# Expert weights loaded into their low-part tiles, rows of ones by small transfers, output stored in eight pieces

### What does this kernel compute?

```python
def ffn(x):                       # 8 experts, F = 176, top 2
    probs = softmax(x @ gate_w.T)
    top_w, sel = top_k(probs, 2);  top_w = top_w / sum(top_w)
    h = silu(x @ w_gate[e]) * (x @ w_up[e])
    return sum over the two chosen e of top_w * (h @ w_down[e])

x = x + 0.5 * ffn(layernorm(x))
x = x + attention(layernorm(x), Wq, Wk, Wv, Wo)     # rope, causal softmax
x = x + 0.5 * ffn(layernorm(x))
```

### What does the change do?

In each feed-forward phase the raw expert weights are loaded straight into `gu_lo` and `dn_lo` (read as plain float32); POOL casts them into the high part and subtracts in place. There is no raw buffer to wait for any more, so SP's wait on `w_parts` is gone, and each expert has semaphores of its own. Experts from 2 on stand behind every fourth xn store instead of every fifth. Other buffers in `v_sb` move to lower addresses.

The rows of ones in `st_k` are written by eight transfers of 8 KB on SP's queue from a small tile of ones (32 x 128 bf16) that POOL sets; they stand behind the first two loads of `yb`. DVE's four memsets are gone.

The output is stored in eight pieces of four tiles (512 KB) from ACT's queue, each when its tiles are mixed; SP keeps the loads only.

```diff
--- before.py
+++ after.py
@@ -186,8 +186,6 @@
         gu_lo = sb("gu_lo", [P, E, KD, 2 * F], F32R)
         dn_hi = sb("dn_hi", [FH, E, 2, D], F32R)
         dn_lo = sb("dn_lo", [FH, E, 2, D], F32R)
-        gu_raw = carve(P, 2, KD, 2 * F)
-        dn_raw = carve(FH, 2, 2, D)
 
         stats = sb("stats", [P, 8, 6])
         mv = sb("mv", [P, 8, 2])
@@ -268,8 +266,8 @@
         ps_total = ps_gu[0][:, 0:E * NT].rearrange("p (e t) -> p e t", e=E)
         ps_owner = ps_y[1][:, 0:2 * SLOT_TILES]
 
-        gu_in = [sem(f"gu_in{i}") for i in range(2)]
-        dn_in = [sem(f"dn_in{i}") for i in range(2)]
+        gu_in = [sem(f"gu_in{e}") for e in range(E)]
+        dn_in = [sem(f"dn_in{e}") for e in range(E)]
         w_parts, w_own = sem("w_parts"), sem("w_own")
         stats_own, moments = sem("stats_own"), sem("moments")
         lgT_ready, lg_ready, count_ready = sem("lgT_ready"), sem("lg_ready"), sem("count_ready")
@@ -310,19 +308,19 @@
         def _(sp):
 
             def load_weights(e):
-                if e >= 2:
-                    sp.wait_ge(w_parts, 2 * (e - 1))
-                sp.dma_start(gu_raw[:, e % 2, :, 0:F], gu_src(w_gate, e)).then_inc(gu_in[e % 2], 16)
-                sp.dma_start(gu_raw[:, e % 2, :, F:2 * F], gu_src(w_up, e)).then_inc(gu_in[e % 2], 16)
-                sp.dma_start(dn_raw[:, e % 2, :, :], w_down[e, :, :].rearrange("(c p) d -> p c d", p=FH)).then_inc(dn_in[e % 2], 16)
+
+                raw = gu_lo[:, e, :, :].bitcast(F32)
+                sp.dma_start(raw[:, :, 0:F], gu_src(w_gate, e)).then_inc(gu_in[e], 16)
+                sp.dma_start(raw[:, :, F:2 * F], gu_src(w_up, e)).then_inc(gu_in[e], 16)
+                sp.dma_start(dn_lo[:, e, :, :].bitcast(F32), w_down[e, :, :].rearrange("(c p) d -> p c d", p=FH)).then_inc(dn_in[e], 16)
 
             load_weights(0)
             load_weights(1)
             for t in range(NT):
                 sp.wait_ge(xn_ready, t + 1)
                 sp.dma_start(xn_dram[t * P:(t + 1) * P, :], xn[:, t % 8, :]).then_inc(xn_stored[t % 8], 16)
-                if t % 5 == 4 and t // 5 + 2 < E:
-                    load_weights(t // 5 + 2)
+                if t % 4 == 3 and t // 4 + 2 < E:
+                    load_weights(t // 4 + 2)
 
             for q in range(DEEP):
                 sp.wait_ge(scattered[q], 16 * len(range(q, SLOT_TILES, DEEP)))
@@ -332,25 +330,20 @@
                     sp.dma_start(yb[:, t % 8, :, :].rearrange("p c d -> p (c d)"),
                                  y_dram[t * P * TOPK:(t + 1) * P * TOPK, :].rearrange("(p c) d -> p (c d)", c=TOPK)
                                  ).then_inc(y_in[t % 8], 16)
-                for q in range(4):
-                    sp.wait_ge(mixed, 8 + 8 * (q + 1))
-                    sp.dma_start(out[q * 8 * P:(q + 1) * 8 * P, :].rearrange("(t p) d -> p t d", p=P),
-                                 x_sb[:, 8 * q:8 * q + 8, :]).then_inc(out_stored, 16)
-                sp.wait_ge(out_stored, 64)
+                sp.wait_ge(out_stored, 16 * (NT // 4))
 
         @block.gpsimd
         def _(pool):
             own = Own(pool, w_own)
             norm_factors(pool, own, minus_half, rstd, nmr, moments)
             for e in range(E):
-                pool.wait_ge(gu_in[e % 2], 32 * (e // 2 + 1))
-                own.then_wait(pool.tensor_copy(gu_hi[:, e, :, :], gu_raw[:, e % 2, :, :]))
-                pool.tensor_tensor(gu_lo[:, e, :, :], gu_raw[:, e % 2, :, :], gu_hi[:, e, :, :].bitcast(F32),
-                                   ALU.subtract).then_inc(w_parts, 1)
-                pool.wait_ge(dn_in[e % 2], 16 * (e // 2 + 1))
-                own.then_wait(pool.tensor_copy(dn_hi[:, e, :, :], dn_raw[:, e % 2, :, :]))
-                pool.tensor_tensor(dn_lo[:, e, :, :], dn_raw[:, e % 2, :, :], dn_hi[:, e, :, :].bitcast(F32),
-                                   ALU.subtract).then_inc(w_parts, 1)
+                gu_raw, dn_raw = gu_lo[:, e, :, :].bitcast(F32), dn_lo[:, e, :, :].bitcast(F32)
+                pool.wait_ge(gu_in[e], 32)
+                own.then_wait(pool.tensor_copy(gu_hi[:, e, :, :], gu_raw))
+                pool.tensor_tensor(gu_lo[:, e, :, :], gu_raw, gu_hi[:, e, :, :].bitcast(F32), ALU.subtract).then_inc(w_parts, 1)
+                pool.wait_ge(dn_in[e], 16)
+                own.then_wait(pool.tensor_copy(dn_hi[:, e, :, :], dn_raw))
+                pool.tensor_tensor(dn_lo[:, e, :, :], dn_raw, dn_hi[:, e, :, :].bitcast(F32), ALU.subtract).then_inc(w_parts, 1)
             for u in range(8):
                 pool.wait_ge(xn_stored[u], 16 * (NT // 8))
             pool.wait_ge(xn_turned, NT)
@@ -588,6 +581,11 @@
             x_high(0, 0)
             x_high(1, 1)
             expert_steps(act, steps)
+            if out is not None:
+                for q in range(NT // 4):
+                    act.wait_ge(mixed, 8 + 4 * (q + 1))
+                    act.dma_start(out[q * 4 * P:(q + 1) * 4 * P, :].rearrange("(t p) d -> p t d", p=P),
+                                  x_sb[:, 4 * q:4 * q + 4, :]).then_inc(out_stored, 16)
 
         @block.tensor
         def _(pe):
@@ -791,16 +789,23 @@
         self.qk_dram = qk_dram
         self.q = [sb(f"q{i}", [ROWS, HG, S]) for i in range(RING)]
         self.k = [sb(f"k{i}", [ROWS, HG, S]) for i in range(RING)]
-        self.filled = sems.new("st_filled")
+        self.one = ctx.enter_context(nc.sbuf_tensor("st_one", [HG * TB, P], BF16))
+        self.one_ready, self.filled = sems.new("st_one_ready"), sems.new("st_filled")
         self.loaded = [sems.new(f"st_loaded{i}") for i in range(RING)]
         self.stored = [sems.new(f"st_stored{u}") for u in range(RTS)]
         self.rT_hi, self.rT_mid, self.rT_lo = (
             ctx.enter_context(nc.sbuf_tensor(f"st_rT_{part}", [P, RTS, 2 * KD, 2 * P], BF16)) for part in ("hi", "mid", "lo"))
 
-    def fill(self, dve):
-
+    def ones(self, pool):
+
+        pool.memset(self.one[:], 1.0).then_inc(self.one_ready, 1)
+
+    def fill(self, sp):
+
+        sp.wait_ge(self.one_ready, 1)
         for k in self.k:
-            dve.memset(k[MAX_ROW:ROWS, :, :].rearrange("p h s -> p (h s)"), 1.0).then_inc(self.filled, 1)
+            for part in range(2):
+                sp.dma_start(self.row(k, part), self.one[:]).then_inc(self.filled, 16)
 
     def row(self, stack, part):
 
@@ -910,6 +915,7 @@
 
             for t in range(2):
                 load_y(t)
+            stacks.fill(sp)
             tiles(sp, step)
             store(NT // 2 - 1)
             load_stacks(4 * len(RUNS) - 1)
@@ -918,6 +924,7 @@
         def _(pool):
             own = Own(pool, pool_own)
             own.then_wait(pool.memset(minus_half[:], -0.5))
+            stacks.ones(pool)
 
             def mix_first(t):
                 pool.wait_ge(weighted, t + 1)
@@ -979,7 +986,6 @@
                 wait(dve, rlo_ready, t - 1)
                 dve.tensor_tensor(rT_rest[:, u % 2, :, :], ps_rT[u % 2][:], beside(rT_hi, u), ALU.subtract).then_inc(rest_ready, 1)
 
-            stacks.fill(dve)
             moments_of = Moments(dve, stats_own, stats, mv, x_sb, rstd, nmr)
 
             def mix_second(t):
@@ -1354,7 +1360,7 @@
                     mm = pe.transpose(ps_m[bank][:, P * i:P * i + P], ctxT[:, half, P * i:P * i + P], ident)
                 mm.then_inc(passed, 1)
 
-            pe.wait_ge(stacks.filled, RING)
+            pe.wait_ge(stacks.filled, 16 * 2 * RING)
             pe.wait_ge(stack_in[0], LOADS)
             for r in range(N1):
                 first_unit(0, r, r, r % 3)
```

### What did one profiled run look like?

One profiled execution on the slowest core, in us unless ns is written; L12 is line 12 of the kernel. 1 busy time (PEld: TensorE's weight loads), 2 busy tenths in 40 slices (PEclk: granted clock), 3 DMA queues, 4 the chain that ended last, 5 costly groups with the idle time before them and its releaser, 6 DMA issues. The chain is left out here.

```text
span 1287.8 us, 23449 instructions
## 1 busy us (share of the span) xinstructions
PE 1033.1 (80%) x6726; PEld 635.5 (49%) x6726; DVE 859.6 (67%) x2603; ACT 644.9 (50%) x1318; POOL 601.2 (47%) x757
## 2 busy tenths in 40 slices
PE   1847998970888569999999999999986659989840
PEld 1326987870676513333333333333274229978740
DVE  5484444435898678988999898989266564444336
ACT  1503554541676505666666666667763305545420
POOL 1925777772798701222222222222204807777750
PEclk9857999995899858999999999999988859999975
DMA  6702222312365521121111111110002602222239
GB/s 220 217 24 69 98 98 98 101 68 73 107 194 177 167 84 51 51 62 59 58 58 58 57 54 52 63 38 2 1 2 78 188 9 94 93 93 96 96 122 320
DMA packets 84073, 117.39 MB, mean 91 GB/s; under 512 B 11358, under 2 KB 64364, under 8 KB 80880
## 3 DMA queue, kind: packets, MB, share of 16 engines
q1 hardware_dynamic: 67200, 79.17, 19.3%
q0 software_dynamic: 13632, 33.59, 7.8%
q10 hardware_dynamic: 3120, 3.15, 0.7%
HBM read 75.48 MB, written 43.78 MB: 93 GB/s over the span
## 5 line engine op out<-in xcount | busy, mean ns | idle before, releaser
L1300 ACT ACTIVATE a_probs<-a_ps_s 128x1024 f32<-128x1024 f32 (+3 forms) x384 | 294.3, 813 | 173.3 <-PE a_ps_s L1332 172.1
L1215 POOL TENSOR_SCALAR_AFFINE_SELECT a_probs<-a_probs 128x256 f32<-128x256 f32 x256 | 102.9, 408 | 369.6 <-ACT a_probs L1300 366.9
L1233 DVE CUSTOM_DVE_ANT_0 a_unused<-a_ps_m,const_sb 128x128 bf16<-128x128 f32 (+3 forms) x512 | 234.2, 485 | 27.1 <-PE a_ps_m L1317 17.0
L1317 PE MATMUL a_ps_m<-st_k,st_q 96*128 96x512 bf16 (+3 forms) x768 | 219.8, 344 | 23.7 <-PEq L157 16.3
L365 POOL DMA_INDIRECT v_sb<-xn_dram,f_token_i x142 | 145.7, 1026 | 103.2 <-issue 69.1
L1235 DVE TENSOR_REDUCE a_max_a<-a_ps_m 128x1 f32<-128x512 f32 x256 | 175.8, 687 | 14.1 <-PE a_ps_m L1317 13.9
L1332 PE MATMUL a_ps_s<-st_q,st_k 98*128 98x512 bf16 (+3 forms) x768 | 180.9, 329 | 1.5 <-ACT a_probs L1300 1.4
L502 DVE TENSOR_TENSOR f_h<-f_ps_gu,f_sg 128x176 f32<-128x176 f32 x142 | 48.5, 342 | 177.2 <-ACT f_sg L570 177.2
L1345 PE MATMUL a_ps_ctx<-a_probs,a_v_st 128*32 128x512 f32 (+3 forms) x1536 | 163.6, 498 | 1.3 <-POOL a_probs L1215 0.7
L1317 PEld LDWEIGHTS a_ps_m<-st_k,st_q 96*128 96x128 bf16 x768 | 67.9, 98 | 196.1 <-DVE a_max_a L1235 55.7
L370 POOL DMA_INDIRECT y_dram<-v_sb,f_pair_i x142 | 143.8, 1013 | 43.5 <-issue 38.3
(11 more groups left out here) (180 smaller groups left out, 2038.1 us busy)
## 6 DMA issues: line engine op xcount, KB each, us to landing
xn_dram<-v_sb SPq DMA_DIRECT2D x64, 128.0 KB, 3.5
p_yb<-y_dram SPq DMA_DIRECT2D x32, 256.0 KB, 2.9
v_sb<-y_dram SPq DMA_DIRECT2D x32, 256.0 KB, 3.9
st_q<-qk_dram SPq DMA_DIRECT2D x16, 384.0 KB
st_k<-qk_dram SPq DMA_DIRECT2D x16, 384.0 KB
qk_dram<-st_rT_hi SPq DMA_DIRECT2D x16, 256.0 KB, 2.8
qk_dram<-st_rT_mid SPq DMA_DIRECT2D x16, 256.0 KB, 3.2
qk_dram<-st_rT_lo SPq DMA_DIRECT2D x16, 256.0 KB, 5.1
```

Of the source, the lines that this page charges most:

```text
L1215: pool.affine_select(out=tri, in_=tri, compare_op=ALU.is_ge, fill=zero, base=0, pattern=[[0, 2], [1, P]], channel_multiplier=-1).then_inc( ...
L1233: dve.tensor_tensor_reduce(unused[:, bank, 0:nk], ps, cst("mask")[:, HALF - nk:HALF], 1.0, NEG, ALU.add, ALU.max, at).then_inc(taken, 1)
L1300: act.activation(probs[:, s % 4, :, 0:nq], ps_s[s % 2][:, :, 0:nq], ACT.Exp, scale=float(HD) ** -0.5).then_inc(exp_done, 1)
L1317: pe.matmul(ps_m[bank][:, 0:nk], q_st[b][0:MAX_ROW, h, P * i:P * i + P], k_st[b][0:MAX_ROW, h, k0:k0 + nk], start=True, stop=True).then_in ...
```

### How long did it take before?

| | |
|---|---|
| median of 3 runs | 1290.14 us (1289.97 to 1292.22) |
| span of the profiled execution | 1287.8 us (its own whole time is not given apart; the median lies 2.3 us above the span) |
| busy PE / DVE / ACT / POOL | 80% / 67% / 50% / 47% |
| DMA | 117.39 MB, mean 91 GB/s |

### What was predicted before the run?

It took another engine to be last at each place: SP's wait on POOL, DVE's memsets, then DVE and transfers both near their limit. Terms -4.1 - 10.5 - 4.6 + 1.0 = -18.2 from 1290.1 gave 1271.9 us, range 1263 to 1279.

### What happened to the run time?

Faster: a run takes 1.3% less time than it did.

The changed kernel takes 1274.3 us (median of 4, 1272.4 to 1275.8) beside 1290.3 us for the kernel before (median of 4): a ratio of 0.987, 95% interval 0.986 to 0.988. Its profiled execution has a span of 1274.1 us where the one before has 1287.8. Forecast: 1271.9, in a range of 1263 to 1279. The medians lie 16.0 us apart and the two profiled executions 13.7: each run's time is 1.7 us above its span, so the profile before lies some 0.8 us under its kernel's median, and the profile after is the slowest of its four runs, 1.5 us above.

A forecast was written before the change was run, and what follows sets the result against it.

The forecast's parts named there:

- part 1: Feed-forward heads: weights loaded without the wait remove the holes between logits but slow DVE's choice; -4.1 and -4.6 us.
- part 2: Start of the projection: ones written by transfers instead of DVE's memsets let PE start earlier; -10.5 us, bounds -13 and -1.3.
- part 3: The end: output pieces stored from ACT's queue beside the result loads; +1.0 us, between -5 and +7.
- The cover on DVE: Feed-forward heads: DVE's choice now runs beside POOL's weight work and slows; net cost +2.4 and +3.4 us.
- at an extra 0.28: DVE's choice: seven operations with both inputs in SBUF each take 0.28 us more beside POOL, 2.0 us together.
- The rival of the held port: DVE's choice: two-SBUF-input operations wait out POOL's step, 0.6 us each, 4.5 us more in all, 1276.4; chance 0.12.
- The second hole: Second feed-forward's head: last logits at 1011.6 instead of 1019.63, 8.0 us gained, error 0 to 2 us.
- the 3.6 that I had named as a sign of being wrong: Feed-forward heads: logits groups stretching over 3.6 us would mean transfers or SP are the bound; 3.32 us was expected.
- the rival of the full queue: Feed-forward heads: backlog stretches SP's issues, holes return as slower groups, weights' part gives nothing; 1280.6, chance 0.08.
- All bytes then need 24.7 + 10.9 = 35.6 us ... in whichever order: The end: loads at 340 GB/s and stores at 386 take 35.6 us from 1249.3, to 1284.9.
- The steps about the mixes and the landing: The end: DVE's last mix about 6 us later after the first load, last store landing some 4 us behind it.
- the slower case: The end: loads and stores side by side slow each other until all gains are lost, at 225 GB/s; chance 0.02.

The follow-up runs named there:

- e5_fifth: Changed kernel with the weight loads of expert 2 on behind every fifth xn store instead of every fourth, without the wait; 1274.3 us, ratio 0.987.
- e10_eightsp: Changed kernel with the eight output pieces issued from SP's queue behind all loads instead of from ACT's; 1275.8 us, ratio 0.989.
- e8_actcast: Changed kernel with the fills of ones behind the projection's load 11 and most of POOL's weight casts on ACT; 1264.1 and 1261.1 us.
- e11_consts: e8_actcast with DVE's cast to before_bf and memset of ones_bf moved to the feed-forward phase's begin; 1262.0 us, ratio 0.980.
- e4_pause: Changed kernel with POOL holding expert 6 back until the one-hot's first DVE work is done, in each feed-forward phase; 1274.9 us, ratio 0.988.

### Why was the prediction right, and where it was not?

**The time was in the range** and 2.4 us above the forecast. Part of that is luck. The sum hides errors of opposite signs: in the profiles part 1 is 5.7 us short of its forecast, part 2 is 1.5 short, and part 3 is 3.0 better. They leave 4.5 us with the 0.3 of everything else, of which the medians show only 2.4.

**Part 1** was forecast at -8.7 and gave -5.4 alone; in the profile of the whole change, -3.0. The mechanism was right: SP's wait went, the first head's last logits came at 58.18. Two terms were mis-sized.
- *The cover on DVE.* The step "at an extra 0.28" for each operation was the error. From choice to one-hot DVE lost 5.5 us in the first phase (21.76 against 16.27 without POOL) and 4.4 in the second (20.69), not 3.4. The kernel before had paid 1.0 of the first, so the net cost was 8.9 us in both, not 5.8. The rival of the held port gave 5.65 per phase and had the mechanism: an operation waits to the end of the POOL instruction that it meets. I gave it 0.12 because L423 took 0.45 once. The rows around it, which I had not weighed, say why (kernel before, POOL then DVE):

```profile
1022.22 1.68 POOL L348 TENSOR_TENSOR f_gu_lo<-v_sb,f_gu_hi 128x704 fp32r<-128x704 f32 x1
...
1024.72 1.54 POOL L352 TENSOR_TENSOR f_dn_lo<-v_sb,f_dn_hi 88x512 fp32r<-88x512 f32 x1
...
1024.66 0.59 DVE L425 TENSOR_TENSOR f_hot<-const_sb,f_chosen 128x256 f32<-128x256 f32 x1
```

  L423 began at 1023.72, when POOL's L348 had 0.18 us to go, so it had almost nothing to wait for: by the offset of 0.14 us found above it would take 0.46, and it took 0.45. At L425 DVE came 0.06 us first, and POOL was stretched instead (1.54 us where 1.26 is its time). The row did not show that nobody is held.
- *The second hole.* Forecast 8.0, measured 5.7. I gave 0 to 2 us as its error and the case of transfers a tenth slower; a loss of that kind came, mostly through one issue of 2.44 us. Two intervals between groups, 3.74 and 4.99 us, pass the 3.6 that I had named as a sign of being wrong. It is the rival of the full queue in a small part: e5_fifth shows that the denser loads cause it. The prediction's ceiling of 321 GB/s, at a share of 1.00, is none: rows 9 has 386 at a share of 1.09.

**Part 2** was forecast at -10.5; alone it gave -10.7 (9.4 to 12.6 by its interval), but -9.0 in its own profile and in that of the whole change, so the close agreement is partly luck. PE's first turn came 17.0 us behind the phase's begin where 15 was said: the issues took 0.67 us each, not 0.61, and the load of tile 4 left 0.5 us later for it. The larger term is its landing: from the issue at 302.09 to ACT's start on it at 306.05 it took 3.96 us, where 2.8 was taken from a load before which nothing was in flight (1.2 us more; in the kernel before, tiles 2 and 3, issued behind two others, landed in 4.1 and 3.9 us). ACT to PE took 5.70 us where 5.56 was taken. The price of 2.0 us a transfer in the prediction names GpSimd's path; these eight are issued from SP, and nothing like 16 us came. The stretch from there to attention was 1.3 us longer, but between kernels alike in it this varies from 133.5 to 137.3 us, so nothing can be read from that.

**Part 3** had the wrong sign: +1.0 forecast, -2.0 in the profile and -2.5 alone. The failed step is "All bytes then need 24.7 + 10.9 = 35.6 us ... in whichever order", and in it the 340 GB/s for the loads. I took the rate of the loads for what the transfers can carry, with only a small allowance for DVE. The kernel before, a window of loads alone, then what SP waited for from 1248 to 1272 (total us, times, longest):

```profile
1253.00:1258.00 5.00, 0.00 (x0) 0.00 (x0) 5.00 (x14) 0.00 (x0) 0.00 (x0) 0.50 1.02 382
...
SPq L332 <- DVE x_sb L524: 12.1, 24, 1.5
```

The loads alone moved 382 GB/s while the ring was filling. From tile 8 on every one of the 24 loads waited for DVE, and DVE worked without a gap, two additions of 0.40 us for 262 KB. My estimate from these is 328 GB/s; the windows from 1258 to 1268 have 328 and 310, and those of e10_eightsp from 1241 to 1261, with DVE as busy, 314 to 337. So DVE set the pace, and the stores, put beside the loads, used what the loads left free; after the change it is DVE that waits for loads. With 382 for the loads the sum would have been 22.0 + 10.9 = 32.8 us, 2.8 less, and part 3 -1.8 instead of +1.0, next to the -2.0 measured. Whether mixing by itself raises the rate (390 to 400 against 382 and 386) no run shows: none has the loads alone with a faster DVE. The steps about the mixes and the landing came out too long: DVE's last mix was 4.5 us later after the first load (6 forecast), and the last landing 2.8 behind it (4). The window that I leaned on against the slower case, 292 GB/s, had a share of 0.91 and small pieces, and says little of large ones.

**The best kernel** of these is e8_actcast: 1264.1 and 1261.1 us in two series, 26 to 28 us under the kernel before; e11_consts can't be told from it. It has the changed kernel's three parts, the fills behind the first loads, and POOL's casts on ACT.

### What carries over to other kernels?

When a wait is removed at the head of a phase, look at what now runs side by side that did not: here three quarters of the 11.9 us that the weights' part won in the heads were lost by DVE waiting for POOL, and it came back only when POOL's work went to a third engine, not when it was delayed. Small transfers are cheap in bytes and dear in a queue's time, so their place in the queue matters more than their number. Before taking a transfer rate from a trace, ask which engine the transfers were waiting for: here the loads ran at the pace of the additions that used them, and what the transfers had left beside them was worth 2 us to the stores.

### What did the runs show of the hardware that I had not expected?

- Loads and stores together moved up to 400 GB/s, stores alone 386, loads alone 382 in one window and 310 to 337 while DVE set their pace. The Trainium skill, "DMA: Bandwidth & Descriptors", section Specifications, names some 358 GB/s as one core's limit of HBM, half of what two cores have; only one core runs here, and the mixed rows, the stores and the faster window of loads stand above it.
- POOL is held by DVE as well: its subtraction took 2.54 us instead of 1.67 beside DVE's 16-bit lots (e4_pause).
- One issue on SP's queue took 2.44 us instead of 0.46, at 309 to 325 GB/s of traffic in the 4 us windows up to it. What in the queue fills up, no run shows.
